# Zeros of the expert slots issued behind the first quarter of the input, and the statistics of the other quarters moved between the first groups

## The edit

SyncE issues the first quarter of the input, the small constants, then the zeros of all slots, and only then quarters 1 to 3 of the input. VectorE does the statistics of quarter 0, and those of quarters 1, 2 and 3 after it has placed groups 0, 2 and 5. GpSimd does the roots of quarter 0 first, and those of quarters 1, 2 and 3 after the scatters of groups 0, 2 and 5. The instructions are otherwise the same.

```diff
@@ SyncE
-            for q in range(XQ):
+            def load_x(q):
                 t = TILES // XQ
                 sp.dma_start(x[:, q * t * D:(q + 1) * t * D].rearrange("p (t d) -> p t d", d=D),
                              x_v[:, q * t:(q + 1) * t, :]).then_inc(s_x[q], 16)
-                if q == 0:
-                    for dst, src in early:
-                        sp.dma_start(dst, src).then_inc(s_early, 16)
+
+            load_x(0)
+            for dst, src in early:
+                sp.dma_start(dst, src).then_inc(s_early, 16)
...
             sp.wait_ge(s_zero, 1)
             zero(ffn[0].slots[0:SLOTS, :], 4, SLOTS, s_zeroed[0])
+            for q in range(1, XQ):
+                load_x(q)
@@ GpSimd
             f = ffn[0]
-            for q in range(XQ):
+
+            def quarter(q):
                 t = slice(q * TILES // XQ, (q + 1) * TILES // XQ)
                 pool.wait_ge(f.var, (q + 1) * GROUPS // XQ)
                 nc.gpsimd.tensor_scalar(veps1[:, t], mv1[:, t, 1], LN_EPS, None, ALU.add).then_inc(f.veps, 1)
...
                 nc.gpsimd.tensor_tensor(rst1[:, t], veps1[:, t], power[:, :], ALU.pow).then_inc(f.root, 1)
                 pool.wait_ge(f.root, q + 1)
                 nc.gpsimd.tensor_tensor(shift1[:, t], neg1[:, t], rst1[:, t], ALU.mult).then_inc(f.rs, 1)
+
+            quarter(0)
             pool.wait_ge(s_zeroed[0], 16)
             for n in range(GROUPS):
                 scatter(f, n, n % RING)
+                if n in (0, 2, 5):
+                    quarter(1 + n // 2)
             pool.wait_ge(s_zeroed_y, 16 * GROUPS)
@@ VectorE
-            for n in range(GROUPS):
-                if n % (GROUPS // XQ) == 0:
-                    dve.wait_ge(s_x[n // (GROUPS // XQ)], 16)
-                for j in range(GT):
-                    last = V.bn_stats(bst[:, n % 2, j, :], xt(n, j))
-                last.then_inc(f.stat, 1)
-                dve.wait_ge(f.stat, n + 1)
-                for j in range(GT):
-                    last = V.bn_aggr(mv1[:, n * GT + j, :], bst[:, n % 2, j, :])
-                last.then_inc(f.var, 1)
+            def measured(q):
+                dve.wait_ge(s_x[q], 16)
+                for n in range(q * GROUPS // XQ, (q + 1) * GROUPS // XQ):
+                    for j in range(GT):
+                        last = V.bn_stats(bst[:, n % 2, j, :], xt(n, j))
+                    last.then_inc(f.stat, 1)
+                    dve.wait_ge(f.stat, n + 1)
+                    for j in range(GT):
+                        last = V.bn_aggr(mv1[:, n * GT + j, :], bst[:, n % 2, j, :])
+                    last.then_inc(f.var, 1)
+
+            measured(0)
             dve.wait_ge(s_early, 16 * N_EARLY)
             for n in range(GROUPS):
                 choose(f, n, 2 + n % 2)
                 place(f, n, n % RING, 4)
+                if n in (0, 2, 5):
+                    measured(1 + n // 2)
```

## What the kernel has to compute

```python
# x: [16, 512, 128] f32, 8192 tokens of 128 numbers
x = x + 0.5 * ffn(layernorm(x), gate_w, gate_b, w1, b1, w2, b2)   # this first stage is where the change acts
x = x + attn(layernorm(x), ...)                                    # 16 heads of 64, most of the time
x = x + 0.5 * ffn(layernorm(x), gate_w, gate_b, w1, b1, w2, b2)

def ffn(h, ...):                       # 8 experts, one for each token, a capacity of 1280 slots each
    logits = x @ gate_w.T + gate_b
    probs = softmax(logits); idx = argmax(probs); top_prob = max(probs)
    pos = cumsum(one_hot(idx))[idx] - 1; keep = pos < capacity
    buf = zeros((E, capacity, D)).at[idx, pos].add(x * keep)      # token rows go to their slots
    hdn = relu(buf @ w1 + b1); eout = hdn @ w2 + b2
    return eout[idx, pos] * (top_prob * keep)

def layernorm(x): return (x - mean) / sqrt(var + 1e-5)
```

## Where the time went without the edit

| what | value |
|---|---|
| median of 3 runs | 2352.73 us (2351.96 to 2352.82) |
| profiled execution, its own time | 2353.17 us |
| span of its trace | 2351.4 us |
| busy share of the span: TensorE, VectorE, ScalarE, GpSimd | 93%, 68%, 66%, 73% |
| statistics of 16 groups on VectorE | from 7.24 to 26.5 us |
| the 64 scatters of the first stage on GpSimd | from 34.72 to 117.93 us |
| scatters' spacing, start to start | 1.26 us, with two of the 64 longer (1.45 and 2.73 us instead of 0.96) |
| VectorE's last group of the first stage placed | 92.0 us |

### One profiled run, no edit

How to read it: one execution, slowest core, us unless ns; L and a number is a source line. 1 busy time by engine, 2 the same in 40 slices (tenths; PEclk the granted TensorE clock), 3 DMA queues, 4 the chain that set the end, 5 groups by cost and what they waited for, 6 DMA issues and landing times.

```text
span 2351.4 us, 46191 instructions
## 1 busy us (share of the span) xinstructions
PE 2186.8 (93%) x16224; PEld 1585.9 (67%) x16224; DVE 1589.8 (68%) x3140; ACT 1548.3 (66%) x3721; POOL 1716.6 (73%) x1702
## 2 busy tenths in 40 slices
PE   4489579999999999999999999999999999998697
PEld 4379546666666666666666666666666666665696
DVE  7546346777777777777777777777777777765464
ACT  4223257777777777777777777777777878775231
POOL 5736467777787878787878787878787878775354
PEclk9999779999999999999999999999999999999798
DMA  8355222111212121212121212121212121211242
GB/s 263 124 171 176 80 63 64 46 55 46 64 50 64 51 64 46 64 46 64 46 64 46 64 46 64 50 64 51 64 46 68 42 68 41 64 41 42 101 151 83
DMA packets 99381, 170.77 MB, mean 73 GB/s; under 512 B 17360, under 2 KB 35152, under 8 KB 98832
## 3 DMA queue, kind: packets, MB, share of 16 engines
q1 hardware_dynamic: 88912, 144.59, 19.2%
q0 software_dynamic: 10240, 23.22, 2.8%
HBM read 36.38 MB, written 47.48 MB: 36 GB/s over the span
## 4 chain that ended last, share of the span: by engine, by line
PE 80%; POOL 3%; ACT 1%; DVE 1%; DMA 1%; issue 1%; SPq 0%; DVEq 0%; ACTq 0%; POOLq 0%
PE ps L937 19%; PE ps L922 19%; PE ps L909 18%; PE ps L894 7%; PE ps L958 5%; PE ps L950 3%; PE ps L849 3%; PE ps L833 2%; POOL ql L515 1%; ACT probs L667 1%; PE ps L871 1%; PE ps L789 1%; DMA rope_t<-rope_t 1%; PE ps L876 1%; POOL qk L510 0%
## 5 line engine op out<-in xcount | busy, mean ns | idle before, releaser
L1281 DVE TENSOR_REDUCE negmax<-ps 128x2 f32<-128x1024 f32 x512 | 613.8, 1219 | 255.7 <-PE ps L909 254.2
L667 ACT ACTIVATE probs<-ps,negmax 128x512 f32<-128x512 f32 x1024 | 697.7, 689 | 85.3 <-DVE negmax L1281 79.5
L922 PE MATMUL ps<-ident,probs 128*128 128x128 f32 x4096 | 541.3, 275 | 3.2 <-ACT arena L675 1.5
L922 PEld LDWEIGHTS ps<-ident,probs 128*128 128x128 f32 x4096 | 459.4, 141 | 94.0 <-ACT arena L675 50.3
L501 POOL TENSOR_TENSOR qk<-rope_t,rope 128x512 f32<-128x512 f32 x256 | 328.0, 1284 | 260.0 <-ACT rope_t L653 240.5
L937 PE MATMUL ps<-arena,ckv 128*64 128x256 f32 x4096 | 498.5, 385 | 0.9 <-DVE arena L1288 0.9
L1288 DVE COPY arena<-ps 128x512 f32<-128x512 f32 x512 | 352.7, 689 | 96.3 <-PE ps L922 95.3
L937 PEld LDWEIGHTS ps<-arena,ckv 128*64 128x64 f32 x4096 | 271.4, 136 | 154.5 <-issue 42.6
L515 POOL TENSOR_TENSOR ql<-qk,qh 128x512 fp32r<-128x512 f32 x256 | 328.2, 1304 | 50.6 <-ACT qh L660 50.5
L510 POOL TENSOR_TENSOR qk<-qk,rope_t 128x512 f32<-128x512 f32 x256 | 327.7, 1280 | 36.7
L675 ACT COPY arena<-ps 128x512 f32<-128x512 f32 x512 | 303.7, 593 | 75.9 <-PE ps L922 75.9
(11 more groups left out here) (138 smaller groups left out, 2721.2 us busy)
## 6 DMA issues: line engine op xcount, KB each, us to landing
rope_t<-rope_t SPq DMA_DIRECT2D x512, 128.0 KB, 2.1
stack<-parts SPq DMA_DIRECT2D x64, 256.0 KB, 4.2
slot_rows<-zeros SPq DMA_DIRECT2D x8, 1290.0 KB, 8.1
arena<-slot_rows SPq DMA_DIRECT2D x16, 516.0 KB, 5.0
slot_rows<-zeros SPq DMA_DIRECT2D x1, 5200.0 KB, 21.4
arena<-slot_rows SPq DMA_DIRECT2D x16, 260.0 KB, 3.9
expert_rows<-zeros SPq DMA_DIRECT2D x16, 256.0 KB, 3.4
w1s<-in_w SPq DMA_DIRECT2D x16, 256.0 KB, 3.6
```

The costliest lines, as they stand in the source:

```text
L667: act.activation(probs[:, v % 2 * 2 + h, :], ps[:, S_BANK + v % 2 * 2 + h, :], ACT.Exp, bias=negmax[:, v % 2, h:h + 1], accum_out=den[:, p ...
L922: last = pe.transpose(ps[:, T_BANK + h, c * P:(c + 1) * P], probs[:, v % 2 * 2 + h, c * P:(c + 1) * P], ident[:, :])
L1281: nc.vector.tensor_reduce(negmax[:, v % 2, :], ps[:, S_BANK + v % 2 * 2:S_BANK + v % 2 * 2 + 2, :], AX, ALU.max, negate=True).then_inc(a_m ...
```

## Forecast, written ahead of the run

GpSimd's chain of 64 scatters was taken to bound the first stage: start 9.3 us earlier, roots adding 11.4 us, sum +2.1 us on 2352.73 us, so 2354.9 us, range 2351.8 to 2359.0.

## On the chip

New time over old: 1.0023, so close to no change.

The changed kernel takes 2359.35 us (median of 10 runs, 2357.8 to 2360.15); the kernel before, with the runs made beside it, 2353.73 us (10 runs, 2351.96 to 2355.11). The ratio is 1.0023 with a 95% interval of 1.0014 to 1.0032: the change makes the kernel slower by 5.6 us. Forecast were 2354.9 us, which is +2.1 us on the 2352.73 us measured until then.

What follows compares the result with a forecast made beforehand.

Steps and rivals of the forecast that it cites:

- What bounds the stage: First stage: it ends with GpSimd's chain of 64 scatters; only the chain's start and what is put into it count.
- The zeros: SyncE's queue: slots' zeros issued at about 6 us, 5.2 MB in some 14 us at 382 GB/s, landing near 21.5 us.
- The start of the chain: GpSimd's first scatter: logits at 21.4 us, VectorE's placing 3.8 us, so start near 25.4 us, 9.3 us earlier.
- What is put into the chain: GpSimd's roots of three quarters, now between scatters: about 3.8 us a quarter with gaps, 11.4 us for three.
- The rival of the prediction: Input quarter 1 lands 3 us or more after 25.2 us, GpSimd stands still, about 2358.5 us; slower overall had chance 0.23.

## Afterwards

### Why the prediction was wrong: right mechanism, three terms too small

Main cause of the measured loss (+5.6 us, 2353.73 to 2359.35 us): GpSimd's roots of three quarters, which used to run while it waited for the slots' zeros, were put between the scatters, where nothing hides them. In the traces they lengthen the chain of scatters by 12.8 us, while the earlier zeros let it start only 6.6 us sooner. With the costly instruction of these roots, the power, replaced by a subtraction, the kernel took 2352.93 us, the time of the kernel before. Of the 6.4 us by which this shortened the chain, 5.3 us are the roots' places and 1.1 us slow scatters late in the chain.

**What bounds the stage: right.** The prediction held that GpSimd's 64 scatters set the stage's end and that only the start of that chain and what is put into it count. The last scatter moved by +6.66 us and the first matmul behind it by +6.62 us. With the first group placed earlier and all else equal, the chain started 1.53 us sooner and the kernel took 1.2 to 2.0 us less. With the interleaving alone, the input as early as ever, it took 2366.45 us, 13.5 us more than before.

**The zeros: near enough.** They were forecast to land near 21.5 us and landed at 22.4 us (issue 6.19, 16.2 us to landing; 21.4 us before). The forecast's own terms, an issue near 6 us and 14 us of transfer, add up to 20 us; the 1.5 us to its 21.5 us had no source. Nothing waited for this landing, as the slot numbers came 4.8 us behind it. The zeros took less time with less issued ahead of them. The Trainium skill, in "DMA: Bandwidth & Descriptors", section "Queues, rings and completion order", states that on each DMA engine descriptors are consumed in ring order, and warns that completion is not first in, first out. The two times, 16.2 us behind one quarter of the input and 21.4 us behind four, agree with the order.

**The start of the chain: the step that failed, 2.7 us.** It was forecast at 25.4 us and came at 28.09 us. The placing of a group had been taken as 3.8 us from the kernel before, where the first group's count was made by TensorE long before VectorE asked, because VectorE was busy with all the statistics. The same trace showed the wait one group later: VectorE stood idle 0.93 us for the count of the second group (until 32.90 us). Now VectorE reaches the first group at once. TensorE's program transposes and gates group 1 ahead of counting group 0, so VectorE stands idle 1.56 us, and 0.20 us more for the exponentials: the placing takes 5.55 us. Another 0.92 us pass from the slot numbers to the first scatter, where 0.1 to 0.2 us had been allowed. The same 0.9 us stood in the trace before, between the landing of the zeros (12.40 + 21.4 = 33.8 us) and the scatter at 34.72 us. The rest, 0.2 us, is in the first group's logits, which TensorE finished 0.1 us later than before, and in VectorE's start on them 0.1 us behind that.

**What is put into the chain: 1.4 us too small.** The prediction took 3.8 us for a quarter, 11.4 us for three. Measured were 4.26 us each, 12.8 us: the four instructions run from 33.16 to 37.00 us, but the scatter behind them begins 0.51 us after the last one and takes 1.10 us instead of 0.96, and this restart costs more than the 0.3 us gap that it replaces. With the interleaving alone the chain grew by the same 12.7 us.

**Slow scatters, not forecast: 0.5 us.** Besides the restarts, the long scatters late in the chain added 0.5 us more than before (82.25 us from first to last start before; 95.54 us after; 13.3 us of growth less 12.8). The forecast of +2.1 us plus these three, 2.7 + 1.4 + 0.5 us, makes 6.7 us, the measured 6.66 us of the first stage. The total moved by 5.6 us in the medians and 6.0 us in the traces; the rest is within the spread of the executions. Against the forecast of 2354.9 us the measured time was 4.5 us higher: 3.5 us of that are the change's own effect (5.6 instead of 2.1 us), and 1.0 us is the kernel before, which stood at 2353.73 us with more runs instead of 2352.73 us.

**The rival of the prediction: not what happened.** It named a late second quarter of the input, 3 us or more, as the way to a slower kernel, because the zeros would move slower when started early. They moved at 386 GB/s, and that quarter, forecast for 25.2 us, was there at about 26.0 us. GpSimd never waited for statistics in the chain: those of the second quarter were done at 31.87 us, 1.2 us before GpSimd had issued the first group's scatters. With the first group placed earlier and the chain begun at 26.56 us there was still no such wait. So the number of that branch, 2358.5 us, came close to the measured time by luck, for another reason. With the queue's order alone, where all statistics stand ahead of the scatters, the late input did cost: 2363.62 us, 10.7 us more than before, VectorE idle 13.59 us for it.

### What to carry to other kernels

Work that an engine does while it waits costs nothing, and the same work put inside its unbroken chain costs all of itself and a restart: compare what the earlier start gives (here 6.6 us) with what the chain gains in length (12.8 us). When a change lets an engine reach a step sooner, do not take the step's time from the old trace; ask which of its inputs were merely ready early there, and read the other engines' program order to see when they would be ready now. Where the forecast is a small difference of two large terms, small parts decide it: gaps, restarts and the time from a semaphore to the start belong in the sum.

### What the runs showed of the hardware

The first scatter behind an idle GpSimd started 0.9 us after what released it, in the traces before and after (33.8 to 34.72 us, and 27.17 to 28.09 us). It took 1.21 us instead of 0.96. Behind GpSimd's own arithmetic the gap was 0.51 us.

Two scatters late in the chain took longer, up to nearly three times as long, and did so in all six traces when VectorE split the weights (copy and subtraction to fp32r, L1385 and L1387 of the kernel before). Timeline of the kernel before:

```profile
91.82 1.45 POOL L473 DMA_INDIRECT slot_rows<-stage,sidx  x1 [0.30 <-issue]
91.93 1.21 DVE L1385 CAST wr<-wqk 128x2048 fp32r<-128x2048 f32 x1
93.18 2.29 DVE L1387 TENSOR_TENSOR wr<-wqk,wr 64x2048 fp32r<-64x2048 f32 x1
93.57 2.73 POOL L473 DMA_INDIRECT slot_rows<-stage,sidx  x1 [0.30 <-issue]
96.60 0.96 POOL L473 DMA_INDIRECT slot_rows<-stage,sidx  x1 [0.30 <-issue]
```

The scatter of 2.73 us starts inside VectorE's subtraction and ends 0.83 us behind it; in the changed kernel the pair came 10 us later (101.71 us, 1.84 us long, and 103.86 us, 2.73 us long), again at VectorE's split (102.21 us). In all six traces the second of the two ends 0.82 to 0.84 us behind the subtraction's end: where it starts 0.39 us into the subtraction it takes 2.73 or 2.74 us, where it starts 1.1 us into it, 2.02 us. Its end thus goes with VectorE's, whatever its start. The first of the two ends 0.12 to 0.13 us behind the end of VectorE's copy in three traces and 0.81 to 0.84 us behind it in the other three. So what the pair adds changes with how the two engines happen to meet (with the smaller ones behind it, 2.4 us in the kernel before, 3.0 us in the changed one, 2.1 us with the first group placed earlier).

The Trainium skill, in "SBUF — State Buffer", section "SBUF: two separate sides", states that VectorE and GpSimd share a port pair which one of them locks for a whole instruction. By the same section of the Trainium skill, while VectorE runs an operation in a two-port mode, which an fp32 copy within SBUF triggers, GpSimd cannot write the descriptors of its DMAs, and a VectorE operation with two inputs in SBUF takes the pair only against a GpSimd operation that reads SBUF. The ends of the scatters in the traces agree with a lock; no run here took the split away, so it is not shown as the cause, and for the subtraction it stays open which access of the scatter would be held.

The power of -0.5 on GpSimd took 2.93 us for 128x16 elements, where a subtraction on the same tiles took 0.22 us.
